# State-space and channel-mixing layer on one core: the next-to-last block's W_v product moved into the closing part, and one scan column's multiply given to VectorE

## The diff under test

The late block's product with W_v leaves the list of the last step. `close()` makes it in two halves of 8 matmuls, at the places where `keep_busy` stood, the first half into the bank of `V_LAST[0]`, the second into the bank of `K_LAST[1]`. The tanh of the late block goes to `x_tok`, the input's buffer, instead of `r_out`; VectorE's four instructions for its output (`out_late`) move from behind the gate to between two `mix` calls, and the store of that block reads `x_tok` in SyncE's `close()`. The last step's split list gains column 12, so VectorE scans it into PSUM and multiplies it by C, and GpSimd no longer does. Two semaphores that counted memsets at the start become one.

```diff
@@ -28,7 +28,7 @@
 
 HEAD_COLS = 2
 SPLITS = [[0, 2, 5, 6, 8, 11, 12, 14], [0, 2, 3, 5, 6, 8, 11, 12, 14]]
-LAST_SPLIT = [5, 6, 8, 9, 11]
+LAST_SPLIT = [5, 6, 8, 9, 11, 12]
 
 F32 = mybir.dt.float32
 ALU = mybir.AluOpType
@@ -60,10 +60,9 @@
                 late_hT1=19, ev0=22, late_k1=24, late_k0=27, late_square=27, late_tanh=31)
 VEC_TAIL = dict(mix1=2, mix0=2, gate=6, x21=15, x20=15, v1=17, v0=18, late_mix1=20, late_mix0=20)
 PE_TAIL = dict(hT0=0, hT1=0, r0=2, r1=2, gT0=3, gT1=3, wo0=4, wo1=4, k1=4, k0=5, xD=6, xa0=6, xa1=6, xo1=7, v0=7,
-               v1=7, late_hT1=9, xo0=9, late_hT0=9, late_k1=12, late_r0=12, late_k0=12, late_r1=13, late_v0=13,
-               late_v1=13)
-TAIL_BANK = dict(v1=2, v0=1, late_r1=1, hT0=0, k1=2, late_v0=0, late_hT1=0, gT1=1, r0=1, hT1=1, r1=0, late_k0=0, k0=0,
-                 late_hT0=2, wo0=1, late_k1=1, late_v1=1, late_r0=2, gT0=0, wo1=2)
+               v1=7, late_hT1=9, xo0=9, late_hT0=9, late_k1=12, late_r0=12, late_k0=12, late_r1=13)
+TAIL_BANK = dict(v1=2, v0=1, late_r1=1, hT0=0, k1=2, late_hT1=0, gT1=1, r0=1, hT1=1, r1=0, late_k0=0, k0=0,
+                 late_hT0=2, wo0=1, late_k1=1, late_r0=2, gT0=0, wo1=2)
 W_BANKS = 3
 
 
@@ -219,6 +218,7 @@
         out_ready = [sem(f"out_ready{v}") for v in range(2)]
         ln_nr = {ln: sem(f"ln{ln}_nr") for ln in nm}
         last_y = sem("last_y")
+        late_v_done, late_out = sem("late_v_done"), sem("late_out")
         (last_gated, last_turned, last_kept, last_wo, last_sq, last_lv2, last_rs2, last_g, last_x2, last_bn, last_mean,
          last_lv3, last_rs3, last_norm, last_hT, last_share, last_mix, last_k, last_r, last_relu, last_kact, last_tanh,
          last_v, last_gv, last_out) = [
@@ -238,7 +238,7 @@
         TAIL_UNITS = sorted(TAIL_BANK, key=PE_TAIL.get)
         MID = [unit for unit in UNITS if unit[:-1] in ("gT", "wo")]
         END = [unit for unit in UNITS if unit[:-1] in ("hT", "r", "k", "v")]
-        LATE = ["late_" + unit for unit in END]
+        LATE = ["late_" + unit for unit in END if unit[0] != "v"]
         PRE = [unit for unit in UNITS if unit not in MID + END]
 
         def at_start(t):
@@ -328,6 +328,7 @@
         WO_LAST = R_LAST = [da_ps[:, 2, :], work[0][:, :]]
         HT_LAST = [y_ps[:, v, :] for v in range(2)]
         V_LAST = [work[1 + v][:, :] for v in range(2)]
+        V_LATE = [V_LAST[0], K_LAST[1]]
 
         def v_block(v, b):
 
@@ -476,15 +477,18 @@
                     if start:
                         load_c(0, 1, True)
                 for mark, c in ended(t, end, late):
-                    for v in range(2):
-                        need_read(sp, t, f"{mark}v{v}")
-                    sp.dma_start(out_v[c], r_out[:, :, :]).then_inc(s["out_stored"], 16)
+                    if c < LAST - 1:
+                        for v in range(2):
+                            need_read(sp, t, f"{mark}v{v}")
+                        sp.dma_start(out_v[c], r_out[:, :, :]).then_inc(s["out_stored"], 16)
                     if late and c == LAST - 2:
                         sp.dma_start(xres[:, LAST % 2, :, :], x_v[LAST]).then_inc(s["xres_loaded"], 16)
                         need(sp, s["dbx_done"], NS * LAST + GN * (GROUPS - 1))
                         sp.dma_start(w_r_raw, halves(W_r)).then_inc(s["w_r_loaded"], 16)
 
             def close():
+                sp.wait_ge(late_out, 2)
+                sp.dma_start(out_v[LAST - 1], x_tok[:, :, :]).then_inc(s["out_stored"], 16)
                 sp.wait_ge(last_out[0], 1)
                 sp.dma_start(out_v[LAST][:, 0:2, :], r_out[:, 0:2, :]).then_inc(s["out_stored"], 16)
                 for j in range(2):
@@ -710,10 +714,12 @@
                     act.activation(zs[:, to, 2 * m:2 * m + 2, :], by_block(bank(v, f"z{m}")), ACT.Tanh).then_inc(s[f"tanh{m}_done"], 1)
 
                 def tanh_r(mark, c):
-                    need(act, s["out_stored"], 16 * c)
+                    to = x_tok if mark else r_out
+                    if not mark:
+                        need(act, s["out_stored"], 16 * c)
                     for v in range(2):
                         need_ready(act, t, f"{mark}r{v}")
-                        act.activation(r_out[:, 2 * v:2 * v + 2, :], by_block(bank(t, f"{mark}r{v}")), ACT.Tanh,
+                        act.activation(to[:, 2 * v:2 * v + 2, :], by_block(bank(t, f"{mark}r{v}")), ACT.Tanh,
                                        scale=0.5).then_inc(read_sem(t, f"{mark}r{v}"), 1)
 
                 def at(stage):
@@ -936,7 +942,7 @@
                 relu(0)
                 share(1, xk, omk, 0)
                 share(1, xr, omr, 1)
-                act.wait_ge(s["out_stored"], 16 * (NT - 1))
+                act.wait_ge(s["out_stored"], 16 * (NT - 2))
                 tanh(0)
                 relu(1)
                 tanh(1)
@@ -1149,14 +1155,14 @@
 
                 def out_late(v):
 
-                    b = by_block(bank(LAST, f"late_v{v}"))
-                    part = r_out[:, 2 * v:2 * v + 2, :]
+                    b = by_block(V_LATE[v])
+                    part = x_tok[:, 2 * v:2 * v + 2, :]
                     need_read(dve, LAST, f"late_r{v}")
-                    need_ready(dve, LAST, f"late_v{v}")
+                    dve.wait_ge(late_v_done, v + 1)
                     dve.scalar_tensor_tensor(b, part, 1.0, b, ALU.add, ALU.mult).then_inc(s[f"gv{v}_done"], 1)
                     need(dve, s[f"gv{v}_done"], LAST)
                     need(dve, ln_sum[3], LAST)
-                    dve.tensor_tensor(part, b, xres[:, 1 - par, 2 * v:2 * v + 2, :], ALU.add).then_inc(read_sem(LAST, f"late_v{v}"), 1)
+                    dve.tensor_tensor(part, b, xres[:, 1 - par, 2 * v:2 * v + 2, :], ALU.add).then_inc(late_out, 1)
 
                 def bias_added():
                     dve.wait_ge(s["xres_loaded"], 16 * NT)
@@ -1227,8 +1233,6 @@
                 gate(0)
                 dve.wait_ge(s["y_added"], NS * NT)
                 gate(1)
-                out_late(0)
-                out_late(1)
                 bias_added()
                 affine_last(0)
                 second(0)
@@ -1240,6 +1244,8 @@
                 mix(0, xk, muk, 1)
                 norm(1)
                 mix(0, h_of, mur, 2)
+                out_late(0)
+                out_late(1)
                 mix(1, xk, muk, 1)
                 mix(1, h_of, mur, 2)
                 out_of(0, by_block(V_LAST[0]), slice(0, 2), 1)
@@ -1514,6 +1520,8 @@
 
                 def k_of(v):
                     pe.wait_ge(last_mix[v], 1)
+                    if v == 1:
+                        pe.wait_ge(late_out, 2)
                     for m in range(KH):
                         last = project(by_half(K_LAST[v])[:, m, :], w_kT, xk[:, :, TOKENS[v]], slice(m * P, (m + 1) * P))
                     last.then_inc(last_k[v], 1)
@@ -1524,6 +1532,8 @@
 
                 def v_of(v):
                     pe.wait_ge(last_kact[v], 1)
+                    if v == 0:
+                        pe.wait_ge(late_out, 1)
                     for b in range(2):
                         tokens = slice((2 * v + b) * P, (2 * v + b + 1) * P)
                         for k in range(KH):
@@ -1531,6 +1541,10 @@
                                              stop=k == KH - 1)
                         if v == 1 or b == 1:
                             last.then_inc(last_v[v], 1)
+
+                def late_v(v):
+                    need(pe, s["kact_done"], LAST)
+                    by_token(V_LATE[v], v, kact, w_vT).then_inc(late_v_done, 1)
 
                 pe.wait_ge(s["scan_done"], KH * (NS * NT - 1))
                 need(pe, s["g_vec"], splits(LAST, NS - 1))
@@ -1549,9 +1563,9 @@
                     for c in range(KH):
                         last = pe.transpose(w_r_bank[:, c, k * P:(k + 1) * P], w_r_raw[:, k, c * P:(c + 1) * P], ident[:, :])
                 last.then_inc(s["w_r_turned"], 1)
-                keep_busy(work[1], 2)
+                late_v(0)
                 h_turned(0)
-                keep_busy(work[1], 1)
+                late_v(1)
                 k_of(0)
                 h_turned(1)
                 pe.wait_ge(s["w_r_set"], 1)
```

More of the change, by code:

```diff
@@ L199, in mamba_rwkv_layer @@
                        + [da_ps[:, m, :] for m in range(DA_BANKS)])
-        names = """w_in_loaded w_x_loaded w_dt_loaded w_bc_loaded w_z_loaded w_z_halved a_loaded w_loaded mu_loaded w_r_in w_kv_in ffn_turned ffn_set warm_set ident0 ident_done flags_done
+        names = """w_in_loaded w_x_loaded w_dt_loaded w_bc_loaded w_z_loaded w_z_halved a_loaded w_loaded mu_loaded w_r_in w_kv_in ffn_turned ffn_set ident0 ident_done flags_done
             a_exped a_set omu_set setup_pe setup_ev
@@ L582, in _ @@
             act.preload_act_table_set(LN_EXP)
-            act.wait_ge(s["flags_done"], 1)
+            act.wait_ge(s["flags_done"], 2)
             def norm(dst, src, rs, nm, done):
@@ L947, in _ @@
         def _(dve):
-            dve.memset(kact[:, 0, :], 0.0).then_inc(s["warm_set"], 1)
```

(3 more changed lines are left out.)

## The program it belongs to

```python
# x: (4, 2048, 256) float32
def layer(x):
    h = layernorm(x)
    x = x + mamba(h)          # below
    return x + ffn(layernorm(x))

def mamba(x_in):              # N = 16 states, D = 256
    xc, z = split(x_in @ W_in)
    delta_raw, B, C = split(xc @ W_x)
    delta = softplus(delta_raw @ W_dt + b_dt)
    dA  = exp(delta[..., None] * -exp(A_log))
    dBx = (delta * xc)[..., None] * B
    h_t = dA_t * h_(t-1) + dBx_t            # scan over 2048 tokens
    y   = sum_n(h_t * C_t) + xc * D_param
    res = (y * silu(z)) @ W_out + x_in
    return layernorm(res) * ln_g + ln_b

def ffn(x):                   # x_prev is x shifted by one token
    xr = mu_r * x + (1 - mu_r) * x_prev
    xk = mu_k * x + (1 - mu_k) * x_prev
    k_act = square(relu(xk @ W_k.T))
    return sigmoid(xr @ W_r.T) * (k_act @ W_v.T)
```

## The kernel as it stood

| | before |
|---|---|
| median of 3 runs | 954.0 us |
| profiled execution | 952.36 us |
| its span | 950.6 us |
| PE / DVE / ACT / POOL busy | 866.8 / 906.0 / 846.4 / 891.1 us |
| first half of the gate (L1147) starts | 924.06 us |
| product of block 15 with W_k (L1321) starts | 936.38 us |
| last VectorE instruction (L1218) starts | 948.01 us |

### Profiler output for the unedited kernel

One profiled execution on the slowest core, in us unless ns is written; L12 is line 12 of the kernel. 1 busy time (PEld: TensorE's weight loads), 2 busy tenths in 40 slices (PEclk: granted clock), 3 DMA queues, 4 the chain that ended last, 5 costly groups with the idle time before them and its releaser, 6 DMA issues.

```text
span 950.6 us, 15856 instructions
## 1 busy us (share of the span) xinstructions
PE 866.8 (91%) x5030; PEld 688.3 (72%) x5030; DVE 906.0 (95%) x989; ACT 846.4 (89%) x2058; POOL 891.1 (94%) x400
## 2 busy tenths in 40 slices
PE   8665688999999899999999899998999899999997
PEld 4345476867878687887868678786778768788885
DVE  4999999999999999999999999999999999999876
ACT  4586889999999899998999999998999999988865
POOL 3899999999999989999999989999999999999970
PEclk9878999999999999999999999999999999999999
DMA  7443555463544635454463634446354444535221
GB/s 217 153 167 127 199 199 190 149 237 140 184 159 180 239 147 185 181 176 159 178 241 149 224 147 170 166 178 246 148 185 180 177 163 173 201 144 191 102 88 44
DMA packets 49938, 163.60 MB, mean 172 GB/s; under 512 B 5248, under 2 KB 33152, under 8 KB 33600
## 3 DMA queue, kind: packets, MB, share of 16 engines
q1 hardware_dynamic: 48528, 161.27, 45.9%
q0 software_dynamic: 512, 1.31, 0.5%
q10 hardware_dynamic: 816, 0.02, 0.1%
HBM read 153.15 MB, written 9.44 MB: 171 GB/s over the span
## 4 chain that ended last, share of the span: by engine, by line
PE 48%; ACT 28%; DVE 14%; issue 9%; DMA 1%; SPq 0%; DVEq 0%; ACTq 0%
PE w_ps L1321 11%; PE y_ps L1312 10%; ACT da_ps L649 10%; PE w_ps L1345 6%; PE w_ps L1354 5%; PE w_ps L1357 5%; DVE da_ps L1027 4%; DVE hg L1043 3%; PE w_ps L1459 3%; DVE hg L1027 2%; PE w_ps L1363 2%; DVE hg L1034 2%; ACT xn_tok L588 2%; ACT h_tok L588 2%; ACT zs L710 1%
## 5 line engine op out<-in xcount | busy, mean ns | idle before, releaser
L539 POOL TENSOR_TENSOR dbx<-u,b_ring 128x1024 f32<-128x1024 f32 x255 | 599.0, 2378 | 8.5 <-DVE hg L1027 5.7
L649 ACT ACTIVATE da_ps<-delta,a_neg 128x512 f32<-128x512 f32 x512 | 340.5, 685 | 22.5 <-DVE hg L1034 7.1
L552 POOL TENSOR_TENSOR hg<-hg,c_ring 128x1024 f32<-128x1024 f32 x123 | 292.4, 2378 | 6.7 <-ACT carry L655 6.3
L1312 PE MATMUL y_ps<-ident,hg 128*128 128x128 f32 x2048 | 262.4, 278 | 10.7 <-POOL hg L552 10.7
L1312 PEld LDWEIGHTS y_ps<-ident,hg 128*128 128x128 f32 x2048 | 240.4, 144 | 37.4 <-issue 17.5
L1027 DVE TENSOR_TENSOR_SCAN da_ps<-da_ps,carry,dbx 128x512 f32<-128x512 f32 x201 | 247.5, 1273 | 2.9 <-ACT da_ps L649 2.9
L1027 DVE TENSOR_TENSOR_SCAN hg<-da_ps,carry,dbx 128x512 f32<-128x512 f32 x183 | 222.8, 1266 | 1.7 <-ACT carry L655 1.2
L1034 DVE TENSOR_TENSOR hg<-da_ps,c_ring 128x1024 f32<-128x1024 f32 x68 | 82.5, 1213 | 0.2
L1043 DVE TENSOR_TENSOR hg<-da_ps,c_ring 128x512 f32<-128x512 f32 x128 | 81.1, 676 | 0.0
L1027 DVE TENSOR_TENSOR_SCAN da_ps<-da_ps,dbx 128x512 f32<-128x512 f32 x64 | 75.6, 1213 | 3.0 <-ACT da_ps L649 2.9
L1321 PE MATMUL w_ps<-xnT_ring,w_in 128*128 128x512 f32 x120 | 61.7, 638 | 16.2 <-ACT xT L691 14.1
(11 more groups left out here) (207 smaller groups left out, 1341.9 us busy)
## 6 DMA issues: line engine op xcount, KB each, us to landing
c_ring<-bc_rows_dram SPq DMA_DIRECT2D x64, 1024.0 KB, 4.7
b_ring<-bc_rows_dram SPq DMA_DIRECT2D x63, 1024.0 KB, 6.7
xres<-in_L_attn_x_in_dram SPq DMA_DIRECT2D x16, 512.0 KB, 4.7
x_tok<-in_L_attn_x_in_dram SPq DMA_DIRECT2D x15, 512.0 KB, 6.0
out_dram<-r_out SPq DMA_DIRECT2D x15, 512.0 KB, 3.2
bc_rows_dram<-bc_rows SPq DMA_DIRECT2D x64, 16.0 KB, 5.5
w_in<-in_L_attn_W_in_dram SPq DMA_DIRECT2D x2, 256.0 KB, 4.3
x_tok<-in_L_attn_x_in_dram SPq DMA_DIRECT2D x2, 256.0 KB, 4.7
```

What stands on the lines that cost most here:

```text
L539: pool.tensor_tensor(dbx[:, n % X_RING, :, :], u[:, ip, :, :], b.to_broadcast([P, KH, LC]), ALU.mult).then_inc(s["dbx_done"], 1)
L552: pool.tensor_tensor(part, part, c_of(n).to_broadcast([P, KH, LC]), ALU.mult).then_inc(s["g_pool"], 1)
L649: act.activation(da_of(n, h), delta[:, ip, h, :], ACT.Exp, scale=a_neg[:, h, n:n + 1]).then_inc(s["da_ready"], 1)
L1312: last = pe.matmul(y_tok[:, b, h * P:(h + 1) * P], hg[:, n % H_RING, h, b * P:(b + 1) * P], ident[:, :], is_transpose=True, start=n == 0 a ...
```

## On the chip

The kernel needs nearly the same time, 0.26% less.

The changed kernel took 950.58 us (median of 13 runs, 948.42 to 951.82) beside 952.51 us for the kernel before (13 runs, 952.04 to 954.58). The ratio is 0.9974 with a 95% interval of 0.9965 to 0.9982: 2.5 us less, between 1.7 and 3.3 us. It is the ratio of the means, 950.50 to 952.95 us; the medians are 1.93 us apart. The forecast was 950.7 us and 3.3 us less. Its favoured band, faster by over 0.3%, was missed by the ratio: the gain is 0.26%.

What follows compares the result with a forecast made beforehand. The prediction took TensorE to bound the kernel in the last columns, with the late W_v product on its path. It summed 954.0 - 3.5 + 0.2 = 950.7 us, with a range from 949.3 to 952.6 us.

Steps and rivals of the forecast that it cites:

- favoured band, faster by over 0.3%: Whole kernel: a time below 951.1 us, given a chance of 0.6.
- The product takes 3.50 us of the path, and costs nothing in the closing part: Last columns: moving the late W_v product takes 3.50 us off TensorE's path; TensorE's waits in the closing part absorb it.
- Column 15 is ready as early as TensorE wants it, a tie: Last columns: GpSimd ends column 15 near 919.9 us, TensorE wants it near 920 us, so nearly all 3.5 us is had.
- GpSimd has to be relieved of column 12: Last step: GpSimd ended column 15 at 920.85 us; without column 12 it waits for scans, VectorE pays 1.27 us more.
- VectorE's moved output slips the mix by 0.5 us, and 0.2 us reaches the end: Closing part: 2.8 us of output in a 2.27 us gap delays the mix about 0.5 us, the end about 0.2 us.
- The moved output and its store could hold up the end by over 4 us: Last half block: VectorE's slip and the 512 KB store delay relu, tanh and stores over 4 us, giving 955 us.

## Review

### Why the prediction held in its range and where it was off

**The main cause.** In the last step TensorE was the engine that block 15's gate (the multiply by silu(z)) waited for, and the next-to-last block's product with W_v took 3.50 us of it just before the last columns were added to y. The change took it out of that place. From the addition of column 10 to the gate of block 15 the distance fell from 12.50 to 9.40 us. With 3.43 us of idle matmuls put back in that place and all else left as changed, the distance was 12.43 us and the kernel took 954.14 us, 1.001 of the kernel before: the gain was gone. With column 12 left on GpSimd and the product moved, the distance was 10.20 us and the kernel took 950.82 us, 0.9983 of the kernel before. So TensorE's time at this place is the cause, and the product moved without column 12 gives 2.30 of the 3.10 us. The other 0.80 us come from column 12's multiply on VectorE, and only with the product moved.

**"The product takes 3.50 us of the path, and costs nothing in the closing part": right.** In the closing part (block 15 alone, `close()`) it replaced idle matmuls in TensorE's waits: the product of block 15 with W_k started 12.32 us behind the gate before and after. With the product there and VectorE's four instructions for its output left out, the gate was 23.96 us ahead of the last VectorE instruction, against 23.95 us before.

**"Column 15 is ready as early as TensorE wants it, a tie": nearly right, and the step that was mis-sized.** The prediction booked all of 3.5 us; 3.10 us came. It was no tie: by the spacing of its matmuls (column 14's eight begin at 919.64 us, 0.11 us apart) TensorE could have begun to add column 15 at 920.52 us, GpSimd ended the column at 920.75 us, 0.23 us too late, and the first matmul began 0.14 us behind that, at 920.89 us. These 0.37 us are nearly all of the missing 0.40 us; the other 0.03 us lie between that matmul and the gate. On the scale of the profile before, which reached this stage 0.70 us earlier, GpSimd ended at 920.05 us, where 919.9 us was forecast, and TensorE could have begun at 919.82 us, where the forecast said near 920 us. Both errors were small; what the sum left out is that the wait and the hand-over from GpSimd to TensorE come off the gain.

**"GpSimd has to be relieved of column 12": right for the changed kernel only.** There it is worth 0.80 us. The same edit alone made the kernel before slower, 954.26 us or 1.0015 of it, because the column stayed longer in PSUM, ScalarE's exps and tanh came 1.2 us later, and TensorE's product waited 1.01 us for that tanh. The prediction did not see this path. It does no harm in the changed kernel, since the product has left the place that waited for the tanh.

**"VectorE's moved output slips the mix by 0.5 us, and 0.2 us reaches the end": right in the end, the slip was smaller.** The mix came 0.31 us later behind the gate, and 0.21 us reached the last instruction. Without those four instructions that distance was 23.96 us, against 24.16 us with them and 23.95 us before.

**"The moved output and its store could hold up the end by over 4 us": they did not.** The output cost 0.21 us, and from the end of the last VectorE instruction to the end of the span it was 2.2 us before and after (950.6 - 948.43 and 948.4 - 946.24).

**The sum and the time.** The two terms measured are -3.10 + 0.21 = -2.89 us, where the prediction had -3.5 + 0.2 = -3.3 us. The times say 2.5 us, with 1.7 to 3.3 us as the interval, which holds 2.89 and just reaches 3.3. That the median, 950.58 us, lies so near to the forecast 950.7 us is luck: the forecast subtracted from 954.0 us, the median of 3 runs, and the kernel before had 952.51 us in 13, 1.49 us less; the medians are 1.93 us apart and not 3.3 us, 1.37 us less. The two errors cancel but for 0.12 us. The gain of 0.26% lies just inside the band within 0.3%, which was given the smaller chance (0.36 against 0.6 for over 0.3%). The gain forecast, 3.3 us, was only 0.4 us beyond that limit, and the 0.40 us lost at column 15 took this margin away.

**What stays open.** The 0.4 us between 2.89 and the 2.5 us of the times are inside the interval. A cost of the single start semaphore (two that counted the first memsets made one) was looked for: with that edit alone the kernel took 952.4 us, 0.9993 of the kernel before (0.9982 to 1.0004). None was found, but an interval that ends at 1.0004 leaves room for just these 0.4 us, and the five profiles with one semaphore all reached the stage later than the two with two, by 0.15 us or more. That is not shown to be the semaphore's doing.

### What to carry to other kernels

Work that nobody waits for yet, standing in the in-order list of the engine on the path, costs its time there (here 3.10 of its 3.50 us) and can cost nothing in a later gap of the same engine; look for idle filler matmuls as places to put it. Before booking the whole of it, work out when the input that comes from another engine is ready, and take off what it is late by and the hand-over, here 0.23 and 0.14 us. A piece that relieves one engine can hold a shared bank longer and hurt alone, so judge the two halves of such a change together as well as singly.

### What the runs showed of the hardware

The multiply of 128x1024 by C takes 2.38 us on GpSimd, which reads the scan from `hg`, and 1.21 us on VectorE, which reads it from PSUM (2378 and 1213 ns on the page before). The Trainium skill, GPSIMD Engine Reference, section 3.1, gives about 2.6 cycles an element for GpSimd and about 1 for VectorE, and from its own measurement of a `tensor_tensor` add a ratio of 1.96 in time; the trace's ratio is 1.96, so it agrees.

A table load on ScalarE took 1.28 us, and the tanh behind it began 1.30 us after the load began (940.16 and 941.46 us). The Trainium skill, ScalarE: Activation LUTs, section "What ACT_TABLE_LOAD costs", gives 1283 ns for the load, which agrees, and adds about 1380 ns of drain to every switch; between this load and the tanh no such drain is to be seen, nor ahead of the load, which began 0.01 us behind the end of the instruction before it (939.31 + 0.84 = 940.15 us). The measurement decides.

Executions drift apart before the changed stage. The last whole gate (block 14) began at 874.63 us before and 875.34 us in the changed kernel, and between 874.63 and 876.39 us over the seven profiles. From the addition of column 10 on the distances repeated in kernels that share the code of the stretch: 9.40 and 9.40, 12.50 and 12.49, 23.95, 23.96, 23.96 and 23.96 us. TensorE's granted clock differed early. By stretches of 10 us, for TensorE (busy us, count, granted clock, DMA share, GB/s), the kernel before:

```profile
80.00:90.00 10.00, 3.60 (x17) 0.69 0.50 191
90.00:100.00 10.00, 7.80 (x48) 0.97 0.52 209
```

and the changed kernel:

```profile
80.00:90.00 10.00, 3.60 (x18) 0.73 0.51 188
90.00:100.00 10.00, 8.64 (x46) 0.76 0.57 207
```

After the same 3.60 us of work in 80 to 90 us, the granted clock over the next 10 us was 0.97 of full speed in one execution and 0.76 in the other, a mixture of the levels of 1.2 and 2.4 GHz, and the first whole gate behind it began at 99.02 and 99.91 us. The two do not go together in every profile: with column 12 alone they were 0.83 and 98.97 us, with the semaphore edit alone 0.87 and 100.98 us. What sets the drift is not shown. So the span of one profile is a poor measure of a change of 3 us, and the distance between two marks in the stage is a good one.
